# Eight sequences in a loop of rounds, or written out as one list of work

**Profile.** The page is one execution under the profiler, slowest core; times in us unless marked ns, Lnnn a source line. Parts: engine busy times, 40 slices in busy tenths (PEclk is TensorE's granted clock), DMA queues, the critical chain, the costliest instruction groups (busy, mean ns, idle before and its releaser), DMA issues. The chain is left out here.

```text
span 4740.0 us, 58354 instructions
## 1 busy us (share of the span) xinstructions
PE 3735.1 (79%) x21740; PEld 1782.1 (38%) x21741; DVE 2234.8 (47%) x3777; ACT 2394.6 (51%) x3653; POOL 407.4 (9%) x290
## 2 busy tenths in 40 slices
PE   4878887888788778877887788778877576198889
PEld 2223333433343333333333343334333333176556
DVE  4433565356535643564356435643565554022222
ACT  1868743874487448744874487448733032011111
POOL 1000000000000000000000000000000100522222
PEclk8989998999899989998999899989998788599999
DMA  5434224322532253224322531343133221211111
GB/s 126 94 81 84 60 53 107 79 59 54 116 76 52 63 113 70 52 59 110 75 54 63 109 79 46 68 108 81 47 70 78 55 42 50 85 44 46 39 42 39
DMA packets 195793, 335.04 MB, mean 71 GB/s; under 512 B 30926, under 2 KB 67919, under 8 KB 194272
## 3 DMA queue, kind: packets, MB, share of 16 engines
q1 hardware_dynamic: 184768, 305.12, 29.0%
q0 software_dynamic: 10752, 26.26, 1.8%
HBM read 221.27 MB, written 110.58 MB: 70 GB/s over the span
## 5 line engine op out<-in xcount | busy, mean ns | idle before, releaser
L830 ACT ACTIVATE prob<-slot 128x1024 f32<-128x1024 f32 (+2 forms) x1280 | 1183.5, 938 | 1376.6 <-PE slot L730 894.8
L837 ACT ACTIVATE slot<-slot 128x1024 f32<-128x1024 f32 x1024 | 1044.9, 1021 | 80.2 <-PE slot L738 80.2
L726 PE MATMUL slot<-turned 99*128 99x512 bf16 (+6 forms) x3072 | 803.5, 337 | 296.0 <-issue 89.3
L1068 DVE TENSOR_REDUCE maxes<-slot 128x1 f32<-128x768 f32 (+7 forms) x768 | 704.0, 954 | 316.9 <-PE slot L755 313.7
L738 PE MATMUL slot<-plain 96*128 96x512 bf16 x2048 | 626.6, 398 | 123.9 <-ACT slot L837 67.3
L770 PE MATMUL o_bank<-prob,vs 128*17 128x512 f32 (+3 forms) x6144 | 678.5, 516 | 19.0 <-ACT o_sb L848 8.7
L752 PE MATMUL slot<-turned 96*128 96x512 bf16 (+3 forms) x1536 | 425.7, 357 | 218.7 <-DMA turned<-head_parts 137.3
L726 PEld LDWEIGHTS slot<-turned 96*128 96x128 bf16 (+1 forms) x3072 | 280.8, 100 | 745.1 <-issue 262.9
L730 PE MATMUL slot<-mask_sb,idb 128*128 128x128 bf16 x2048 | 402.6, 225 | 0.0
L868 POOL TENSOR_TENSOR tmp<-tmp,table_sb 128x1024 f32<-128x1024 f32 x68 | 166.4, 2447 | 2647.3 <-ACT tmp L813 1638.3
L752 PEld LDWEIGHTS slot<-turned 96*128 96x128 bf16 x1536 | 133.0, 105 | 509.3 <-DVE maxes L1068 164.3
(11 more groups left out here) (143 smaller groups left out, 3575.0 us busy)
## 6 DMA issues: line engine op xcount, KB each, us to landing
head_parts<-parts SPq DMA_DIRECT2D x312, 256.0 KB
turned<-head_parts SPq DMA_DIRECT2D x455, 128.0 KB, 7.7
plain<-head_parts SPq DMA_DIRECT2D x231, 128.0 KB, 6.9
turned<-head_parts SPq DMA_DIRECT2D x65, 384.0 KB, 5.9
turned<-head_parts SPq DMA_DIRECT2D x65, 256.0 KB, 5.7
plain<-head_parts SPq DMA_DIRECT2D x33, 384.0 KB, 4.7
xs<-in_x SPq DMA_DIRECT2D x10, 1024.0 KB, 17.5
rows<-xn SPq DMA_DIRECT2D x9, 1024.0 KB, 4.3
```

The costliest lines, as they stand in the source:

```text
L726: last = nc.tensor.matmul(dst, head(turned, g % 2, 1, j, rows_)[:, kb * P:(kb + 1) * P], head(turned, g % 2, 0, j, rows_)[:, lo:lo + w], s ...
L830: nc.scalar.activation(dst.rearrange("p (h n) -> p h n", h=heads)[:, :, 0:w], slot[:].rearrange("p (h n) -> p h n", h=heads)[:, :, 0:w], A ...
L837: nc.scalar.activation(slot[:], slot[:], ACT.Exp, scale=SCALE, accum_out=sums[:, qb, h:h + 1]).then_inc(drained(item), 1)
L1068: nc.vector.reduce_max(maxes[:].rearrange("p (j t) -> p j t", t=TT)[:, j:j + heads, qb], slot[:].rearrange("p (h n) -> p h n", h=heads)[:, ...
```

**Timings so far.**

| what | value |
|---|---|
| device time, median of 3 runs | 4729.66 us |
| lowest, highest | 4726.42, 4732.17 us |
| span of the profiled execution | 4740.0 us |
| TensorE matmul (PE) busy | 3735.1 us, 79% |
| ScalarE (ACT) busy | 2394.6 us, 51% |
| VectorE (DVE) busy | 2234.8 us, 47% |
| GpSimd (POOL) busy | 407.4 us, 9% |
| instructions | 58354 |
| instruction queues q8, q14 of the DMA | 2.85 and 0.81 MB |

**Reference program.**

```python
x = L0_attn_x                                   # (8, 1024, 256), 16 heads of 16
x = x + attn(layernorm(x), w_qkv, w_out, b_out)
#   q, k, v = split(x @ w_qkv.T); q_rot, k_rot = rotary(q), rotary(k)
#   num = exp(q_rot @ k_rot.T / 4)              # causal part alone is used
#   den = sum(exp(q @ k.T / 4), -1)             # without rotary, over all keys
#   y = where(causal, num / den, 0) @ v;  y @ w_out.T + b_out
h = layernorm(x)
h = h + mla_attention(rmsnorm(h, norm1_w))
#   q = rope(h @ Wq.T); latent = layernorm(h @ Wdkv.T, ln_g, ln_b)
#   k, v = rope(latent @ Wuk.T), latent @ Wuv.T; softmax(causal(q @ k.T / 4)) @ v @ Wo.T
h = h + moe(rmsnorm(h, norm2_w))
#   top = argmax(logits) of 4 experts; relu(x @ W1[top].T + b1) @ W2[top].T + b2
out = x + h
```

**Modification.** The loop, its opening and its closing are one list, for which one plan counts the semaphores from start to end; nothing is cleared and no barrier stands between rounds. Work for sequences outside 0 to 7 is left out of the list, and with it the dummy rows and the copied ninth input. Where the end of a round had protected a buffer, a wait takes its place. Indices of sequences are constants instead of registers.

```diff
+def items_of_all():
+
+
+    def placed(items, b):
+        items = [(*x[:-1], x[-1] + b) for x in items]
+        return [x for x in items if 0 <= x[-1] < B]
+
+    first = items_of_start()
+    items = first + [x for b in range(B - 1) for x in placed(items_of_loop(), b)]
+    return items + placed(items_of_end(), B - 1), len(first)
...
-    rows = nc.dram_tensor("rows", ((B + 1) * T + 1, 2 * D), F32, kind="Internal").ap()
-    chosen = nc.dram_tensor("chosen", (B + 1, P, TT, EXPERTS), F32, kind="Internal").ap()
+    rows = nc.dram_tensor("rows", (B * T + 1, 2 * D), F32, kind="Internal").ap()
+    chosen = nc.dram_tensor("chosen", (B, P, TT, EXPERTS), F32, kind="Internal").ap()
...
-        def run(items, b, starts=False):
+        def run(items, early):
             plan = Plan(items)
-            xin = xs if starts else x_plain
+
+            def starts(item):
+                return plan.at[item] < early
+
+            def xin_of(q):
+                return xs if q < 2 else x_plain
...
-                            if prior:
+                            if prior and q >= 2:
                                 sp.wait_ge(pv_done, plan.pv[prior] + 1)
                             turn = plan.last_before(lambda k: k[0] == "turn" and k[1] == "xt0", item)
                             if turn:
                                 filled(sp, turn)
-                            sp.dma_start(xin[:, :, :], x_of(q)).then_inc(x_landed, 16)
+                            sp.dma_start(xin_of(q)[:, :, :], x_of(q)).then_inc(x_landed, 16)
                         elif kind == "residual":
-                            if plan.last_before(lambda k: k[0] == "rows", item):
-
-                                sp.wait_ge(rows_out, 48)
+                            turn = plan.last_before(lambda k: k[0] == "turn" and k[1] == "xt0" and k[3] < 2, item)
+                            filled(sp, turn)
+                            prior = plan.last_before(lambda k: k[0] == "rows", item)
+                            if prior:
+
+                                sp.wait_ge(rows_out, 48 * (plan.rows[prior] + 1))
...
-                            rows_q = rows[0:(B + 1) * T].rearrange("(b t p) c -> b p t c", b=B + 1, p=P)
-                            rows_q = rows_q[bass.ds(b + q + 1, 1)].rearrange("b p t c -> (b p) t c")
+                            rows_q = rows[0:B * T].rearrange("(b t p) c -> b p t c", b=B, p=P)
+                            rows_q = rows_q[q]
                             wait_normed(sp, 2, q)
                             sp.dma_start(rows_q[:, :, 0:D], xn[:]).then_inc(rows_out, 16)
                             sp.wait_ge(onehot_ready, plan.pick[("pick", q)] + 1)
-                            sp.dma_start(chosen[bass.ds(b + q + 1, 1)].rearrange("b p t e -> (b p) t e"),
...
                         elif what == "yt0":
+                            last_ot = plan.last_before(lambda k: k[0] == "ot" and k[1] == 0, key)
+                            pe.wait_ge(t_drained, plan.bank[last_ot] + 1)
...
-                                if last_ot:
-
-                                    pe.wait_ge(t_drained, plan.bank[last_ot] + 1)
+                                pe.wait_ge(t_drained, plan.bank[last_ot] + 1)
...
                                     for h in range(2):
-                                        if ("v", a, h, q) in plan.slot:
-                                            wait_drained(pe, ("v", a, h, q))
+                                        wait_drained(pe, ("v", a, h, q))
...
+                            prior = plan.last_before(lambda k: k[0] == "ot" and k[1] == 0, item)
+                            if prior and g == 0 and j == 0 and qb == 0:
+
+                                act.wait_ge(t_drained, plan.bank[prior] + 1)
...
+                                if what == "yt0" and c == 0 and not starts(item):
+                                    unit = plan.last_before(lambda k: k[0] == "proj", item)
+                                    filled(dve, ("swap", *unit[1:]))
+                                    dve.wait_ge(cos_done, plan.unit[unit] + 1)
...
+                            prior = plan.last_before(lambda k: k[0] == "rows", item)
+                            if prior:
+                                dve.wait_ge(rows_out, 48 * (plan.rows[prior] + 1))
...
-            for s in in_loop:
-                nc.sync.sem_clear(s)
-            nc.all_engine_barrier()
-
-        run(items_of_start(), 0, starts=True)
-        with nc.Fori(0, B - 1, 1) as b:
-            run(items_of_loop(), b)
-        run(items_of_end(), B - 1)
+        run(*items_of_all())
...
-        "x": np.concatenate([np.asarray(L0_attn_x), np.asarray(L0_attn_x)[:1]]),
+        "x": np.asarray(L0_attn_x),
...
```

More of the change, by code:

```diff
@@ L272, in last_before @@
     def last_before(self, kind_test, item):
-        n = self.at[item]
-        found = [x for x in self.items[:n] if kind_test(x)]
-        return found[-1] if found else None
+        for n in range(self.at[item] - 1, -1, -1):
+            if kind_test(self.items[n]):
+                return self.items[n]
 def build(nc, x, wqkv, wout, bout, norms, wq, wdkv, wuk, wuv, wo, lnp, gate, gate_b, w1, b1, w2, b2,
           cos, sin, perm, ident_f, ident_b, mask_b, before, starts, tile_ids, token_ids, no_token, zero_row, out):
-    rows = nc.dram_tensor("rows", ((B + 1) * T + 1, 2 * D), F32, kind="Internal").ap()
-    chosen = nc.dram_tensor("chosen", (B + 1, P, TT, EXPERTS), F32, kind="Internal").ap()
+    rows = nc.dram_tensor("rows", (B * T + 1, 2 * D), F32, kind="Internal").ap()
+    chosen = nc.dram_tensor("chosen", (B, P, TT, EXPERTS), F32, kind="Internal").ap()
     build_sequences(nc, x, wqkv, wout, bout, norms, wq, wdkv, wuk, wuv, wo, lnp, gate, gate_b,
@@ L385, in build_sequences @@
         rows_out = sem("rows_out")
-        in_loop = ([v_step, x_landed, residual_landed, table_landed, normed, bias_added,
-                    cos_done, rot_done, split_done, onehot_ready, pv_done, o_drained, t_filled, t_drained,
-                    max_split, max_out, rows_out] + slot_filled + slot_drained + parts_out + stack_in + max_in)
         consts = [(wqkv_sb, wqkv), (idf, ident_f), (idb, ident_b), (mask_sb, mask_b), (perm_sb, perm)]
@@ L447, in x_of @@
             def x_of(q):
-                return x[bass.ds(b + q, 1)].rearrange("b (t p) d -> p (b t) d", p=P)
+                return x[q].rearrange("(t p) d -> p t d", p=P)
             def unit_before(n):
@@ L509, in _ @@
                         elif kind == "group":
-                            if starts and item == ("group", 0, 2, 0):
+                            if item == ("group", 0, 2, 0):
                                 for dst, src in late_consts:
@@ L525, in _ @@
                                 turn = plan.last_before(lambda k: k[0] == "turn" and k[1] == "xt0", item)
-                                if turn and par == 0:
+                                if turn and turn[3] >= 2 and par == 0:
                                     filled(sp, turn)
@@ L551, in _ @@
                             sp.wait_ge(onehot_ready, plan.pick[("pick", q)] + 1)
-                            sp.dma_start(chosen[bass.ds(b + q + 1, 1)].rearrange("b p t e -> (b p) t e"),
+                            sp.dma_start(chosen[q],
                                          onehot[:]).then_inc(rows_out, 16)
                             sp.dma_start(rows_q[:, :, D:2 * D], xs[:]).then_inc(rows_out, 16)
-                    if starts:
-                        sp.wait_ge(s_const, 16 * (len(consts) + len(late_consts)))
+                    sp.wait_ge(s_const, 16 * (len(consts) + len(late_consts)))
                     for i in range(2):
@@ L591, in turn @@
                             wait_normed(pe, 0, q)
-                            src = lambda t: xin[:, t, c * P:(c + 1) * P]
+                            src = lambda t: xin_of(q)[:, t, c * P:(c + 1) * P]
                         elif what == "yt0":
+                            last_ot = plan.last_before(lambda k: k[0] == "ot" and k[1] == 0, key)
+                            pe.wait_ge(t_drained, plan.bank[last_ot] + 1)
                             src = lambda t: y0[:, t, c * P:(c + 1) * P]
@@ L709, in _ @@
                             if i == 0 and part == 0:
-                                if a == 0 and (a, g, q) in plan.stacked:
+                                if a == 0:
                                     pe.wait_ge(stack_in[g % 2], 16 * plan.stacked[(a, g, q)])
-                                elif a == 1:
+                                else:
                                     pe.wait_ge(max_in[g % 2], 16 * plan.maxed[(g, q)])
@@ L797, in _ @@
                         kind, q = item[0], item[-1]
-                        if starts and kind in ("turn", "proj", "v"):
+                        if starts(item) and kind in ("turn", "proj", "v"):
                             continue
@@ L884, in token_stats @@
```

(27 more changed lines are left out.)

**Effect.** Change in run time: -3.7%.

The median of four runs is 4559.43 us (4550.3 to 4566.2), against 4730.91 us of the kernel before beside them: ratio 0.9631, interval 0.9615 to 0.9647, 171 us faster. In the forecast the time was 4595 us, range 4550 to 4640.

A forecast was written before the change was run, and what follows sets the result against it. A round was taken as bound by TensorE and ScalarE handing the three PSUM slots to each other. The terms 96 + 2 + 9 + 20 + 8 = 135 us led from 4730 to 4595 us, range 4550 to 4640.

The forecast's parts named there:

- The six inner meetings: At the six boundaries between rounds of the loop: 16 us each from idle time and slower clock, 96 us together.
- The first and the last meeting: At the boundaries after the opening and before the closing part: 2 of 7.0 and 9 of 10.7 idle us regained.
- The projection of the ninth sequence: In the last round, projecting a sequence that does not exist is left out: 31.6 us of TensorE, taken as 20.
- The finish of a sequence before the first: In the first round, finishing a sequence that does not exist is left out: worth perhaps 8 us.
- The way to the other side: Written-out list, seven times the code: fetching it anew starves issue 25 us per round, about 4770 us; 0.03 for slower.

The follow-up runs named there:

- second profile of the new kernel: The kernel after run once more, unchanged, on another chip: 4571.7 us, ratio 0.9655 to the kernel before.

**Why the prediction was right in its direction and 36 us short.**

The main cause of the gain is that the meetings between rounds are gone: the Block's end, the wait for all DMAs, the clearing of the semaphores, the barrier and the loop's branch. Six inner ones cost 17.1 us each, 102 of the 181 us by which the span fell: at such a place TensorE had stood idle 14.9 us on average, and in the new kernel the first scores of the next round follow the last transposes of the old one within 0.1 us. The second cause is the work that the list leaves out, 52 to 55 us.

**The six inner meetings: right, with terms that made up for each other.** The prediction took 16 us each (15.6 us of idle time, less 1 us left over, and 1.5 us back from the clock), 96 us; it was 17.1 us each, 102 us. The mean idle time was 14.9 us and not 15.6, none of it was left over, and the other 2.2 us, by subtraction, lie behind the gap, where the clock was low. Steps taken apart on the chip: with nothing changed but the loop written out and everything else of the meetings kept, the kernel took 4706.7 us against 4740.3 us, and a meeting became 3.8 us cheaper (mean idle time 11.1 instead of 14.9 us). With one wait put into the new kernel, TensorE's for the last split parts to be in DRAM, the kernel took 4622.0 us against 4571.7 us on another chip, and the half round grew by 9 to 10 us of the 17. With the five engines made to meet on one semaphore and no DMA waited for, the kernel took 4582.8 us, and the half round grew by 4.2 us; SyncE comes last there, when VectorE has split the last operand and its transfers are issued, and that stretch is part of the wait for DMAs too. What is left of the 17.1 us, some 3 to 4 us, is by subtraction the Block's ends, the clearing and the barrier. The last meeting shows the same without subtraction: with the loop written out, all meetings kept and the ninth projection left out, no transfer was landing there, and TensorE idled 3.4 us in place of 11.0 us, at the full clock. So a meeting was dear here because it drained the DMAs: the split operands (parts) of heads 8 to 15, which the next round needs only in its third group of heads, had to be in DRAM before TensorE could begin on the first, whose operands had long been in SBUF.

The clock was part of it. In the 9 us behind the first inner boundary the granted clock was 0.67 (0.64 to 0.81 at the six), part of them at the lower level of 1.2 GHz; without the idle time it is 1.00 there, 2.4 GHz throughout. The Trainium skill, page "TensorE: Matmul & The Clock Gate", section "What's actually happening", has an idle array fall to 1.2 GHz; by that rule the trace agrees: in the gap of the kernel before, a window of 2 us with no matmul in it shows 0.50, half the full speed.

**The first and the last meeting: right.** Said: 2 us of 7.0 idle ones, since the next stack was really still on its way, and 9 of 10.7. Measured: at the first, TensorE's idle time fell from 7.0 to 3.9 us (5.5 us in the second profile of the new kernel), and what it waits for now is that stack:

```profile
343.05 0.61 PE L738 MATMUL slot<-turned 96*128 96x512 bf16 x1 [3.94 <-DMA turned<-head_parts]
```

The last meeting cost 10.4 us (second half of the last round with the projection 211.3 us with and 200.9 us without it). Without the projection the last round took 415.7 us with that meeting and 412.6 us without it, 3 us; so the two terms aren't independent.

**The projection of the ninth sequence: the step that failed.** The prediction counted 31.6 us of TensorE's work and took 20 us, since "this half is mostly bound by TensorE, but it has waits of its own". Put back alone into the new kernel it cost 41.8 us in its round and 41 us in the time (4613.0 us against 4571.7 us on another chip), and taken out of the kernel with meetings (loop written out) it shortened its round by 46.9 us, part of which is the cheaper meeting behind it: twice what was taken. Waits of a chain are not room. TensorE idled 33.3 us in that half without the projection and 40.7 us with it, for the same stacks and the same maxima; a stack's load starts only when TensorE has reported an earlier product, so 32.6 us of work put between push the load and the wait for it behind. The prediction had also left out the transposes of x ahead of the projection, 2.1 us, and the 4.9 us in which TensorE came to wait for the rotation on VectorE.

**The finish of a sequence before the first: undersized.** Said 8 us, "beside a half in which ScalarE is as full as TensorE". That reading was off: in 252 us of that half TensorE was busy 222.9 us and ScalarE 199.2 us. The half shrank by 16.5 us in the first two profiles, but 6.9 of them also went when the loop alone was written out and the finish stayed, with a granted clock of 0.99 in place of 0.96. Between profiles of like clock it is 12.7 us (0.96: before, and the second profile of the new kernel) and 10.7 us (0.99: with and without the finish, meetings kept), against 12.9 us by which TensorE is less busy (217.1 and 204.3 us, clock 0.99). So the finish is worth 11 to 13 us, and the rest of the 16.5 goes with the clock, for a reason that is open.

**The way to the other side: did not happen.** It was that a written-out list must fetch its code anew and starve the engines by 25 us a round. The instruction queues moved 3.29 MB against 3.66 MB before, and the loop written out alone was 34 us faster, not slower. The body of the loop (5,674 instructions on the four compute engines in the window of its second round) was fetched anew each round before, too. First the instruction queues in that round of the loop, 825 to 1295 us, then in the same round of the new kernel, 788 to 1243 us:

```profile
q8 instruction: 22, 0.36, 0.3%
q14 instruction: 13, 0.11, 0.1%
```

```profile
q8 instruction: 19, 0.31, 0.3%
q14 instruction: 10, 0.08, 0.1%
```

The Trainium skill, page "Runtime: NRT & Kernel Launch", section "Instruction fetch mechanics", says that fetching ahead is purely sequential and that a taken branch to a far target stalls until its page has come; the trace agrees in kind: in the 6 us before TensorE started at the first inner boundary the loop had four packets in its instruction queues, the kernel with the loop written out one, and the latter's idle time was 3.8 us less on average.

In the sum of the two profiles: 102 + 6 for the inner rounds, 4 for the opening, 16.5 for the half with the finish, 52.9 for the last round with its meeting, against 96 + 2 + 8 + 29: of the 46 us between the 135 foretold and the 181 of the spans about 22 are the ninth projection, 8 the half with the finish and 12 the inner rounds. Some 10 of the 46 are the long profile of the kernel before, since the medians differ by 171 us; in which stretches they lie isn't known.

**What to carry to other kernels.**

Read a meeting between rounds off the feeding engine's idle time at the boundary, and count with it what the clock needs to come back; if that meeting waits for all DMAs, look at what is still landing there: here it was transfers that the next step didn't need, 9 to 10 of 17 us, and the meeting with nothing landing left TensorE idle for 3.4 us. Counting semaphores that run through removed nearly all of it. Take the mean over all boundaries and not the gap of one. A loop body that is the same for every round may do work for rounds that don't exist: here one such piece of work cost more than its full busy time on TensorE, 41.8 us for some 33, so give no discount for that engine's waits, unless what it waits for is seen to come at a time that its own earlier work doesn't set. Two terms that meet at one boundary (here a projection and the meeting that waits for its stores) are priced together.

**What the runs showed of the hardware.**

The backward branch of this loop with its registers cost about 4 us a round (3.8 us of the half round, 3.8 us of idle time on average), about as much as the 4.2 us for a bare meeting of five engines on one semaphore. A round of the loop moved 0.47 MB through the instruction queues in its second pass, so its code was not kept from pass to pass; written out, the same round moved 0.39 MB. A full meeting with no transfer under way left TensorE idle for 3.4 us at a granted clock of 1.00; with 256 KB stores landing it was 11.1 us on average with the loop written out, and the clock in the 9 us behind the first inner gap was 0.63. Rounds 2 to 6 of three profiles with the same program there took 2266.5, 2272.4 and 2276.8 us, and of two with meetings 2336.6 and 2325.5 us, so that one profile of each doesn't resolve less than half a per cent of that stretch.
